# A two-layer graph network kernel: three of eight groups of scalar products per node block moved from VectorE to ScalarE

### What does this kernel compute?

```python
h = jnp.maximum(_layernorm(x, axis=-1), 0.0)
x = x + _L0_gnn_ref(h, edge_index, edge_attr_4, ...)
...
agg = jax.ops.segment_sum(msgs, row, num_segments=N)
a0, a1 = _split(agg)
x0, x1 = _split(node_features)
# _tp(x0, x1, a0, a1, wu000, wu011, wu101, wu110):
out0 = (jnp.einsum('eu,ev,uvw->ew', x0, a0, wu000)
        + INV_SQRT3 * jnp.einsum('euk,evk,uvw->ew', x1, a1, wu110)) / np.sqrt(fan0)
out1 = (jnp.einsum('eu,evk,uvw->ewk', x0, a1, wu011)
        + jnp.einsum('euk,ev,uvw->ewk', x1, a0, wu101)) / np.sqrt(fan1)
```

### What was edited?

`z0_product` for groups 5, 6 and 7 is left out of VectorE's order. ScalarE makes them instead, each as eight copies of the 64 aggregates (128x64), scaled by one column of the node's scalars per copy, into a buffer `pa` with a slot for each of the three groups. They stand in ScalarE's order at three places between its copies at the head of a block, all of them ahead of `std(b-1)`. TensorE takes groups 5 to 7 from `pa` and counts them by a semaphore of their own.

```diff
--- before.py
+++ after.py
@@ -49,6 +49,7 @@
 GZ = 2 * F + 2 * S
 KC = A0 // P
 HG = -(-NB // 4)
+ZD = 5
 assert KC * P == A0
 
 WB = 0
@@ -173,6 +174,7 @@
         h_t, h_t_sb, z1_mm, z1_used = sem("h_t"), sem("h_t_sb"), sem("z1_mm"), sem("z1_used")
         u_norm, u_fin, g_made = sem("u_norm"), sem("u_fin"), sem("g_made")
         w000_scaled = sem("w000_scaled")
+        z0_prod_act = sem("z0_prod_act")
         z0_prod, z0_t, z0_t_sb, z0_mm = sem("z0_prod"), sem("z0_t"), sem("z0_t_sb"), sem("z0_mm")
         u0_c, u0_mm = sem("u0_c"), sem("u0_mm")
         g_done, g_t, g_t_sb = sem("g_done"), sem("g_t"), sem("g_t_sb")
@@ -199,6 +201,7 @@
         w1x1 = part(V * V)
         mb = part(3 * 512)
         pz = part(3 * 512)
+        pa = part((8 - ZD) * 512)
         gT = part(1024)
         aT = part(KC * P)
         ab = aT[:, 0:A0]
@@ -771,10 +774,7 @@
                 z0_product(3)
                 out1_sum(2)
                 z0_product(4)
-                z0_product(5)
                 out1(3)
-                z0_product(6)
-                z0_product(7)
                 out1_sum(3)
                 if not first:
 
@@ -984,6 +984,17 @@
                         act.wait_ge(z0_mm, b * 8)
                     a.activation(gT[:, half * 512:half * 512 + 512], ps[:, 4, :], ACT.Copy).then_inc(g_t_sb, 1)
 
+                def z0_product(j):
+                    act.wait_ge(agg_sb, b + 1)
+                    if not first:
+
+                        act.wait_ge(z0_t, b * 8 - 7 + j)
+                    for u in range(8):
+                        lo = 512 * (j - ZD) + S * u
+                        prod = a.activation(pa[:, lo:lo + S], aS[p][:, 0:S], ACT.Copy,
+                                            scale=hS[:, ds(b, 1), 8 * j + u:8 * j + u + 1].rearrange("p b f -> p (b f)"))
+                    prod.then_inc(z0_prod_act, 1)
+
                 def z0_copy(j):
                     act.wait_ge(z0_t, b * 8 + j + 1)
                     if not (first and j < 2):
@@ -994,9 +1005,12 @@
                 if not last:
                     copy_sums(b + 1)
                 g_copy(0)
+                z0_product(ZD)
                 if not last:
                     copy_aggregates(b + 1, 1 - p, first)
+                z0_product(ZD + 1)
                 g_copy(1)
+                z0_product(ZD + 2)
                 if not last:
                     copy_factors(b + 1, 1 - p)
                 if not first:
@@ -1214,12 +1228,17 @@
 
                 def z0_turned(j):
 
-                    pe.wait_ge(z0_prod, b * 8 + j + 1)
+                    if j < ZD:
+                        pe.wait_ge(z0_prod, b * ZD + j + 1)
+                        src = pz[:, 512 * (j % 3):512 * (j % 3) + 512]
+                    else:
+                        pe.wait_ge(z0_prod_act, b * (8 - ZD) + j - ZD + 1)
+                        src = pa[:, 512 * (j - ZD):512 * (j - ZD) + 512]
                     if not (first and j < 2):
 
                         pe.wait_ge(z0_t_sb, b * 8 + j - 1)
                     for c in range(4):
-                        last = turn(ps[:, 2 + j % 2, c * P:c * P + P], pz[:, 512 * (j % 3) + c * P:512 * (j % 3) + c * P + P])
+                        last = turn(ps[:, 2 + j % 2, c * P:c * P + P], src[:, c * P:c * P + P])
                     last.then_inc(z0_t, 1)
 
                 def z0_product(j):
```

### Where does the old version spend its time?

How to read it: one execution, slowest core, us unless ns; L and a number is a source line. 1 busy time by engine, 2 the same in 40 slices (tenths; PEclk the granted TensorE clock), 3 DMA queues, 4 the chain that set the end, 5 groups by cost and what they waited for, 6 DMA issues and landing times.

```text
span 4954.2 us, 56344 instructions
## 1 busy us (share of the span) xinstructions
PE 2920.1 (59%) x14794; PEld 1812.4 (37%) x14794; DVE 3350.1 (68%) x5316; ACT 1570.2 (32%) x5020; POOL 3391.8 (68%) x3420
## 2 busy tenths in 40 slices
PE   0030000002777777776888888888877777777768
PEld 0030000001222222222666666666654444544445
DVE  9969910003555555554999999999987778778762
ACT  0000000001333333332333333333325555555541
POOL 0777777777777777776777777777607777777760
PEclk9999999999999999999999999999989999999986
DMA  5021000002444344336111111111105556555572
GB/s 204 7 45 27 6 6 7 7 7 62 109 107 104 103 104 104 104 104 88 30 29 31 32 29 31 29 32 29 27 19 154 156 157 157 157 157 157 156 126 47
DMA packets 341989, 377.32 MB, mean 76 GB/s; under 512 B 211574, under 2 KB 261944, under 8 KB 341560
## 3 DMA queue, kind: packets, MB, share of 16 engines
q0 software_dynamic: 153760, 303.39, 24.9%
q1 hardware_dynamic: 163528, 52.18, 4.4%
q10 hardware_dynamic: 24656, 21.24, 1.3%
HBM read 322.46 MB, written 54.11 MB: 76 GB/s over the span
## 4 chain that ended last, share of the span: by engine, by line
PE 35%; POOL 27%; issue 18%; DVE 14%; DMA 4%; ACT 1%; DVEq 1%; ACTq 0%; POOLq 0%; SPq 0%
PE ps L1140 16%; POOL sorted L401 16%; POOL acc L422 11%; PE ps L1095 5%; PE ps L1231 4%; DVE acc L613 3%; PE ps L1211 3%; DVE room L596 3%; DVE acc L741 2%; DMA acc<-t_rows,acc 2%; DVE room L707 1%; PE ps L1192 1%; DVE acc L496 1%; PE ps L1265 1%; PE ps L1351 1%
## 5 line engine op out<-in xcount | busy, mean ns | idle before, releaser
L401 POOL DMA_INDIRECT sorted<-srec,spos x1564 | 1668.6, 1067 | 608.8 <-issue 476.1
L1140 PE MATMUL ps<-room 128*128 128x512 f32 x1760 | 817.8, 608 | 1112.8 <-DVE room L596 1112.8
L422 POOL DMA_INDIRECT acc<-t_rows,acc x880 | 838.6, 953 | 417.6 <-issue 256.8
L422 POOL DMA_INDIRECT room<-h_rows,rw x880 | 831.9, 945 | 318.9 <-issue 289.9
L1140 PEld LDWEIGHTS ps<-room 128*128 128x128 f32 x1760 | 318.2, 191 | 1611.7 <-DVE room L596 1246.3
L613 DVE TENSOR_TENSOR acc<-acc,ps 128x512 f32 x440 | 300.6, 683 | 468.4 <-PE ps L1140 468.2
L1325 PE MATMUL ps<-ws,acc 128*128 128x448 f32 x880 | 427.5, 612 | 115.1 <-ACT acc L1061 115.1
L916 ACT ACTIVATE ps<-rw 128x12 f32<-128x12 f32 x220 | 40.7, 185 | 1414.0 <-DMA rw<-sorted 802.6
L842 DVE TENSOR_TENSOR acc<-acc,ps 128x768 f32<-128x768 f32 x220 | 209.9, 954 | 248.7 <-issue 166.4
L1095 PE MATMUL ps<-cst,room 128*128 128x128 f32 x1862 | 304.8, 289 | 120.8 <-DVE room L707 62.9
L586 DVE MEMSET acc<- 128x25088 f32 x1 | 21.0, 20965 | 524.9 <-issue 524.9
(11 more groups left out here) (155 smaller groups left out, 5105.8 us busy)
## 6 DMA issues: line engine op xcount, KB each, us to landing
sorted<-srec,spos POOLq DMA_INDIRECT x1564
sorted<-acc ACTq DMA_DIRECT2D x1, 14080.0 KB, 51.2
room<-h_rows,rw POOLq DMA_INDIRECT x880, 2.7
acc<-sorted SPq DMA_DIRECT2D x44, 320.0 KB, 3.6
acc<-t_rows,acc POOLq DMA_INDIRECT x880, 3.0
srec<-in_rec POOLq DMA_DIRECT2D x46, 272.0 KB
t_rows<-base SPq DMA_DIRECT2D x49, 176.0 KB, 1.9
acc<-in_x SPq DMA_DIRECT2D x1, 3920.0 KB, 62.0
```

The source lines that it names most:

```text
L401: nc.gpsimd.indirect_dma_start(out=eD[l], out_offset=bass.IndirectOffsetOnAxis(ap=spos[:, h, k:k + 1], axis=0), in_=srec[:, h, k * r:(k + ...
L422: nc.gpsimd.indirect_dma_start(out=dst, out_offset=None, in_=table, in_offset=bass.IndirectOffsetOnAxis(ap=idx, axis=0)).then_inc(done, 16)
L1140: last = t.matmul(ps[:, 2 * (s % 2) + w, :], oh[:, s % 2, 2 * w + cc, :], xu[:, t5, 2 * w + cc, 3 * V:XU], start=(cc == 0), stop=(cc == 1))
```

### What were the times without the change?

| what | before |
|---|---|
| median of 3 runs | 4962.36 us (4939.0 to 4962.39) |
| profiled execution | 4956.36 us, its span 4954.2 us |
| busy over the span: PE, DVE, ACT, POOL | 59%, 68%, 32%, 68% |
| node stage | about 2355 to 3697 us from the span's start |
| in 2500 to 2900 us: PE, DVE, ACT, POOL busy | 339.12, 372.46, 140.70, 293.88 us of 400 |
| granted TensorE clock in that stretch | 0.96 |

### What happened to the run time?

New time over old: 1.0202, so slower.

The changed kernel takes 5057.64 us (median of 9 runs, 5042.93 to 5077.8) against 4959.89 us (10 runs, 4939.0 to 4962.39): the ratio is 1.0202, with a 95% interval of 1.0184 to 1.0220. It is slower by 98 us.

What follows compares the result with a forecast made beforehand. Two stretches in series bound each node-stage block: VectorE up to the third product, then TensorE. Saving about 0 and a 1.25 us stall over 48 blocks (+60 us) gave 5024 us, slower by 1.2%, range 4968 to 5080.

Steps and rivals of the forecast that it cites:

- VectorE's saving is worth nothing: Node stage: three products, 0.64 us each, leave VectorE behind the third product, where TensorE is the limit; gain about 0.
- Eight small operations take 2.0 us: ScalarE, one group of scaled copies: estimated 0.25 us per operation at 64 columns, 2.0 us for a group.
- Where the loss starts: VectorE stalls for ScalarE's late square root; the third product, TensorE's stretch behind it and the next block move by it.
- The size of the wait: Square root ended by 2915.9 instead of 2913.7, VectorE wants it at 2914.66: stall 1.25 us per block, +60 us over 48.
- The strongest way to the other side: ScalarE's small operations every 0.14 us, group 1.1 us, root in time: 4930 us; faster by over 0.5% 0.07.

### Why was the prediction right in direction and low in size?

The forecast was 5024 us (4968 to 5080), slower; measured were 5058 us, slower by 98 us where 60 us had been forecast. The main cause of the loss is one packet of eight scaled copies, 2.0 us, that stands on ScalarE between its second copy of g (the block's other product, which TensorE turns in two halves) and the square root that VectorE waits for. It makes VectorE late, TensorE idle for longer, and thereby TensorE's granted clock lower. With the copy of the factors and the square root put ahead of that packet, and everything else of the change kept, the kernel takes 4945.7 us against 4946.6 us before (ratio 1.0002, 0.9968 to 1.0035).

- **VectorE's saving is worth nothing: right.** The forecast said that the three products taken off VectorE lie where TensorE sets the pace. In a kernel with five products on VectorE and none on ScalarE, the node stage took 1307.8 us, as before; VectorE's wait for TensorE ahead of a block grew from 1.3 to 3.0 us.
- **Eight small operations take 2.0 us: right.** The estimate came from operations of 2 and 160 columns; the trace shows 2.01 us, 338 ns each. The Trainium skill has the same on its page "ScalarE: Activation LUTs", section "What ACT_TABLE_LOAD costs": an operation with one per-partition pointer operand takes about 280 ns + 0.833 ns per element, and consecutive ones overlap by about 93 ns. An estimate from that page is 333 ns and 8 x 240 ns + 93 ns = 2.01 us; the trace agrees.
- **Where the loss starts: right.** The forecast put it on VectorE's wait for the square root, and everything behind moves with it. The trace shows this wait in every block (27.8 us over the 35 blocks from 2500 to 3500 us, 0.79 us each; none in the kernel before), and a kernel that only adds ScalarE's packets, with all products still made by VectorE, loses 72 of the change's 76 us in the node stage.
- **The size of the wait: too large.** The forecast added up all three packets and the old work ahead of the root, and got a stall of 1.25 us per block. But ScalarE waited for TensorE's second turn of g anyway (3.29 us in the kernel before, still 0.21 us after the change at full clock); the first two packets went into that wait whole. Only the third counts, and most of its 2.0 us went into ScalarE's idle time before the root (0.48 us) and the time by which the root had been early (0.97 us). At full TensorE clock 0.37 us of stall is left. A kernel with that one packet alone on ScalarE was as slow as the one with three (5048.8 us, ratio 1.0218).
- **TensorE's clock: missing.** The forecast had no term for it. The stall lengthens TensorE's idle time before the third product from 1.0 us to between 1.6 and 2.4 us, and the granted clock drops from 2.4 to 1.2 GHz more often: for 178 us of the node stage instead of 85 us. The slow stretches hurt twice. On the products behind the third turn they cost TensorE's own time, which has no slack (the 16 products take 1.47 us instead of 1.09 us). On the second turn of g (3.22 us instead of 2.05 us) they make ScalarE's copy late, then the packet, then the root, and the stall becomes 1.5 us. With 14 turns of the identity per block put into TensorE's idle time in both kernels, the clock was at 2.4 GHz for all but 10 us of the node stage, the stall at 0.38 us, and the loss 23.6 us in the node stage and 23.4 us in the timed medians. Of the 75.8 us of the profiled execution about 24 are thus the late root itself, and about 52 came by way of the clock.

So that the time fell within the range is in part luck: one term, the stall, was three times too large (1.25 us for 0.37 us at full clock), and a larger one, the clock, was left out. The strongest way to the other side, a root in time thanks to quicker small operations, did not come, as those took just what was estimated. The Trainium skill's page "TensorE: Matmul & The Clock Gate", section "What's actually happening", says that the gate sets the clock by how busy the engine has been recently; the filled kernels agree, with a granted clock of 1.00 against 0.94 and 0.97.

What stays open: the fill closes two gaps at once, so it isn't shown which of them brings the clock down. And the timed executions lost some 20 us more than the node stage of the profiled one. As this excess is gone in the filled pair (23.4 us timed, 23.6 us in the node stage), it is probably the clock too, but no trace of such an execution shows it.

### What carries over to other kernels?

Before work is moved to an engine with much idle time, find what other engines wait for in that engine's order, and put the moved work behind it: here moving one packet behind two small entries of ScalarE's order took the ratio from 1.0202 to 1.0002. An engine busy 93% of a stage, as VectorE was here before the change, need not be its limit; look at which wait ends last at the stage's loop, and whether the work taken away lies before or behind the hand-over to the next engine. And when a small stall lands on TensorE, count what it does to the granted clock: here that cost twice as much as the stall itself.

### What did the runs show of the hardware that was not expected?

Executions of one and the same kernel fall into two groups some 40 us apart (for the kernel before, in 19 executions on one chip, four at 4908.6 to 4912.3 us, fourteen at 4945.6 to 4953.1 us, and one between them at 4927.5 us). The traces place the difference at the very end. Kernel before, then the changed kernel, each in its last 50 us, the output stage (the number behind the busy times is the granted clock):

```profile
4900.00:4954.00 54.00, 51.80 (x148) 32.96 (x146) 6.54 (x15) 5.74 (x12) 0.00 (x0) 0.50 0.14 44
```

```profile
4960.00:5007.00 47.00, 45.37 (x217) 30.45 (x216) 9.22 (x21) 8.94 (x18) 0.00 (x0) 0.90 0.23 72
```

TensorE is busy nearly all the time in both (96% of each window), once at 1.2 GHz throughout and once mostly at 2.4 GHz. In four of the eight profiled executions (the kernel before is one) the program's end has one unbroken stretch at 1.2 GHz of 88 to 97 us; from the last node block to the end they take 1265 to 1270 us. In the other four no stretch there is longer than 13 us, and they take 1223 to 1243 us. This is one reason why the profiled execution of the changed kernel (5009 us) looks better than its timed ones; the other is the clock in its node stage. What decides between the two is not shown.

A low clock need not cost anything. In three of the eight profiled executions, the changed kernel's among them, the granted clock was also at one half for some 860 us well ahead of the node stage. From 480 to 900 us, where the clock was 0.50, TensorE had no work at all in the changed kernel (0.00 us busy). The kernel before had full clock there (1.00, also 0.00 us busy), and both reached the first block of the node stage after the same time, 2381.6 and 2381.3 us. So the mean granted clock of a whole execution says little; the stretch that it falls on decides.
